# Source table in the weighted tail, target product in the message layer's head, node part of the output inside the message layer

**Trace summary.** One profiled execution on the slowest core, in us unless ns is written; L12 is line 12 of the kernel. 1 busy time (PEld: TensorE's weight loads), 2 busy tenths in 40 slices (PEclk: granted clock), 3 DMA queues, 4 the chain that ended last, 5 costly groups with the idle time before them and its releaser, 6 DMA issues. The chain is left out here.

```text
span 3468.7 us, 66919 instructions
## 1 busy us (share of the span) xinstructions
PE 3089.3 (89%) x24616; PEld 2676.8 (77%) x24616; DVE 1758.8 (51%) x5381; ACT 1285.8 (37%) x2184; POOL 2329.2 (67%) x2978
## 2 busy tenths in 40 slices
PE   1699999999799989978999998867999999999996
PEld 0477777777588768867777777757999999999996
DVE  6999994243433324346675765564333333333334
ACT  4655553010200000014665665543433333333333
POOL 3476663787677677856777777507777777777770
PEclk9799999999899989977999999966766776767665
DMA  4355556777667767751212221222222222222221
GB/s 157 137 193 184 184 186 225 258 270 263 211 238 276 256 235 243 278 160 37 47 44 47 47 47 43 84 77 45 46 45 44 46 45 46 44 46 46 45 45 31
DMA packets 162468, 433.59 MB, mean 125 GB/s; under 512 B 62937, under 2 KB 105090, under 8 KB 141798
## 3 DMA queue, kind: packets, MB, share of 16 engines
q1 hardware_dynamic: 91528, 303.37, 24.4%
q0 software_dynamic: 70624, 126.01, 15.3%
HBM read 335.70 MB, written 93.49 MB: 124 GB/s over the span
## 5 line engine op out<-in xcount | busy, mean ns | idle before, releaser
L1329 PE MATMUL ps<-arena 128*128 128x288 bf16 x7644 | 1102.7, 291 | 21.9 <-DVE arena L1112 21.9
L1984 POOL DMA_INDIRECT arena<-table,idx_all x832 | 792.9, 953 | 359.3 <-issue 253.1
L816 POOL DMA_INDIRECT work_all<-parts_dram,idx_all x768 | 822.9, 1072 | 236.7 <-POOL pause L814 205.6
L1329 PEld LDWEIGHTS ps<-arena 128*128 128x128 bf16 x7644 | 766.1, 100 | 220.0 <-DVE arena L1112 18.1
L1455 POOL DMA_INDIRECT arena<-table,idx_all x512 | 516.1, 1008 | 172.3 <-issue 152.8
L2157 PE MATMUL ps<-M,arena 96*128 96x96 f32 x1664 | 443.3, 366 | 32.0 <-DVE arena L2094 29.1
L2157 PEld LDWEIGHTS ps<-M,arena 96*128 96x128 f32 x1664 | 334.6, 249 | 34.0 <-issue 32.4
L2088 DVE COPY arena<-ps 80x1024 bf16<-80x1024 bf16 x104 | 71.4, 687 | 491.9 <-PE ps L2143 491.9
L1208 PE MATMUL ps<-arena,spare 128*128 128x245 bf16 x975 | 292.6, 307 | 29.5 <-ACT arena L872 19.1
L2159 PE MATMUL ps<-arena 80*128 80x96 bf16 x2496 | 303.6, 242 | 0.0
L872 ACT ACTIVATE arena<-ps 128x980 bf16<-128x980 f32 x234 | 231.4, 991 | 165.0 <-PE ps L1208 165.0
(11 more groups left out here) (383 smaller groups left out, 5155.5 us busy)
## 6 DMA issues: line engine op xcount, KB each, us to landing
arena<-blocks_dram SPq DMA_DIRECT2D x117, 1568.0 KB
blocks_dram<-arena SPq DMA_DIRECT2D x39, 1568.0 KB
arena<-table,idx_all POOLq DMA_INDIRECT x1344
parts_dram<-arena SPq DMA_DIRECT2D x28, 504.0 KB, 3.2
work_all<-parts_dram,idx_all POOLq DMA_INDIRECT x768
ea_dram<-arena SPq DMA_DIRECT2D x1, 4992.0 KB, 13.2
TAB<-ea_dram SPq DMA_DIRECT2D x13, 384.0 KB
arena<-ea_dram SPq DMA_DIRECT2D x1, 4992.0 KB, 14.6
```

Of the source, the lines that this page charges most:

```text
L816: eng.indirect_dma_start(out=gat_rows[kk % 3][:, u, :], out_offset=None, in_=parts_dram[:, :], in_offset=bass.IndirectOffsetOnAxis(ap=idx_ ...
L1329: last = nc.tensor.matmul(apply_ps[n % 2], blk[m % 3][:, b, :], Hs[:, b, :], start=b == 0, stop=b == NB - 1)
L1984: eng.indirect_dma_start(out=rows[g % NROW][:, u, :], out_offset=None, in_=table[:, :], in_offset=bass.IndirectOffsetOnAxis(ap=idx_all[:, ...
```

**Starting point.**

| what | value |
|---|---|
| median of 3 runs | 3462.83 us |
| profiled execution, its span | 3470.47 us, 3468.7 us |
| mean granted clock of PE | 0.862 |
| busy: PE, PEld | 3089.3 us (89%), 2676.8 us (77%) |
| busy: DVE, ACT | 1758.8 us (51%), 1285.8 us (37%) |
| busy: POOL | 2329.2 us (67%) |

**Computes.**

```python
# third layer (weighted): agg[v] = sum of affine[e] * x[src[e]]
out = concat(x, agg) @ mlp_w.T + mlp_b
x = layernorm(x + out)
# fourth layer; mlp(h) = batchnorm(relu(h @ W + b)) over all rows
node_feat = mlp(x, W_node)                      # 6250 x 96
edge_feat = mlp(edge_attr, W_edge)              # 106250 x 96
message   = mlp(concat(x[src], x[dst], edge_feat), W_msg)
agg = segment_sum(message, dst)
x = layernorm(x + agg + node_feat)
```

**Patch.**

- In the rounds, the memset ahead of each gather and the wait for it are gone.
- The weighted tail also makes the source table: PE's order is products 0 and 1, then per chunk the transposes of the finished X, result product c + 2, the source product. ACT copies both results, SP stores the table in the same block. DVE clears `aggX` and POOL sets the spare row of ones there.
- The block of node products is gone. The head of the message layer now makes the edge constants, turns X without the copy by ACT, does the target and node products and their stores, while POOL's gathers may start with the block. The degree row goes to row F of `aggX`.
- The sum of rT comes with the relu of L1843; squares, node batch norm and the scale's transpose run at groups 4 to 13 of the message loop; at groups 14, 16, ... 46 PE multiplies three tiles of node features and DVE adds them into X.
- In the final stage ACT sums one half of the columns, PE does one product per tile straight from `aggX` (97 rows), and ACT's copies are gone.

```diff
         for u in range(U):
-            if k or u:
-                nc.gpsimd.memset(pause[:, :], 0.0).then_inc(paused, 1)
-                eng.wait_ge(paused, kk * U + u - (r - 1))
             eng.indirect_dma_start(
                 out=gat_rows[kk % 3][:, u, :], out_offset=None, in_=parts_dram[:, :],
                 in_offset=bass.IndirectOffsetOnAxis(ap=idx_all[:, GFIRST + k, u:u + 1], axis=0)).then_inc(got[kk % 3], 16)
...
         xT = work[2]
+        newT = [work[0], work[2]]
+        p_T, p_xT, p_pmm, p_p, p_tab = sem("p_T"), sem("p_xT"), sem("p_pmm"), sem("p_p"), sem("p_tab")
...
+    eng.wait_ge(nd_read, NCH)
+    nc.gpsimd.memset(spare[F:F + 1, :], 1.0)
...
+    for c in range(NCH):
+        eng.wait_ge(p_p, c + 1)
+        eng.dma_start(table[c * CW:(c + 1) * CW, :].rearrange("(b p) f -> p b f", p=P), TAB[:, c * CB:(c + 1) * CB, :]).then_inc(p_tab, 16)
+    eng.wait_ge(p_tab, 16 * NCH)
...
+    def new_rows(c):
+        eng.wait_ge(p_T, c + 1)
+        if c >= 2:
+            eng.wait_ge(p_pmm, c - 1)
+        nc.scalar.activation(newT[c % 2][0:F, :], flat(ps45[0:F, 0:CB, :]), ACT.Copy).then_inc(p_xT, 1)
+    def source_operands(c):
+        eng.wait_ge(p_pmm, c + 1)
+        nc.scalar.activation(TAB[:, c * CB:(c + 1) * CB, :], ps67[:, 0:CB, 0:F], ACT.Copy).then_inc(p_p, 1)
...
-    for c in range(NCH):
-        stddev(eng, ttr[c % 2], s1r[c % 2], v1r[c % 2], c)
+    for c in range(NCH + 2):
+        if c < NCH:
+            stddev(eng, ttr[c % 2], s1r[c % 2], v1r[c % 2], c)
+        if 1 <= c <= NCH:
+            new_rows(c - 1)
+        if c >= 2:
+            source_operands(c - 2)
...
+    eng.wait_ge(nd_sum, NCH)
+    nc.vector.memset(aggT[:, :], 0.0)
...
-    for c in range(NCH):
+    def result_product(c):
...
+    def turn_result(c):
+        eng.wait_ge(nd_out, c + 1)
+        if c:
+            eng.wait_ge(p_xT, c)
+        for j in range(CB):
+            last = nc.tensor.transpose(ps45[0:F, j, :], X[:, c * CB + j, :], ident[:, :])
+        last.then_inc(p_T, 1)
+    def source_product(c):
+        eng.wait_ge(p_xT, c + 1)
+        if c:
+            eng.wait_ge(p_p, c)
+        for j in range(CB):
+            last = nc.tensor.matmul(ps67[:, j, 0:F], newT[c % 2][0:F, j * P:(j + 1) * P], mat("Wsrc"), start=True, stop=True)
+        last.then_inc(p_pmm, 1)
+    result_product(0)
+    result_product(1)
+    eng.wait_ge(er_relu, NG)
+    eng.wait_ge(eaT_sb, NG)
+    for c in range(NCH):
+        turn_result(c)
+        if c + 2 < NCH:
+            result_product(c + 2)
+        source_product(c)
...
-        with nc.Block() as block:
-@block.scalar
-def _(eng):
...
-    def load(c, r):
-        eng.wait_ge(p_T, c + 1)
-        eng.sem_inc(loop_gate, 1)
-        nc.scalar.activation(nodes[r], X[:, bass.ds(c * CB, CB), :], ACT.Copy).then_inc(p_in, 1)
...
-    def source_operands(c):
-        eng.wait_ge(p_pmm, c + 1)
-        eng.sem_inc(loop_gate, 1)
-        nc.scalar.activation(TAB[:, bass.ds(c * CB, CB), :], ps23[:, 0:CB, 0:F], ACT.Copy).then_inc(p_p, 1)
...
-        eng.wait_ge(p_q, c + 1)
-        for j in range(CB):
-            last = nc.tensor.matmul(ps45[:, j, 0:F], nodesT[r][0:F, j * P:(j + 1) * P], mat("Wdst"), start=True, stop=True)
-        last.then_inc(p_qmm, 1)
-        eng.wait_ge(p_p, c + 1)
-        for j in range(CB):
-            last = nc.tensor.matmul(ps23[:, j, 0:F], nodesT[r][0:F, j * P:(j + 1) * P], mat("Wsrc"), start=True, stop=True)
-        last.then_inc(p_pmm, 1)
-        eng.wait_ge(p_r, c + 1)
-        nc.tensor.matmul(ps6[0:F, :], mat("Wnode"), nodesT[r][0:F, 0:4 * P], start=True, stop=True)
...
-    eng.dma_start(spare[F:F + 1, 0:NP], degrow.rearrange("(a b) p -> a (b p)", a=1)).then_inc(f_deg, 16)
+    eng.wait_ge(p_split, 1)
+    for r in range(2):
+        eng.dma_start(qtable[NP + r * (P // 2):NP + (r + 1) * (P // 2), :], qpad[r * (P // 2):(r + 1) * (P // 2), :]).then_inc(m_q[r], 16)
+    for c in range(NCH):
+        eng.wait_ge(p_split, c + 2)
+        eng.dma_start(qtable[c * CW:(c + 1) * CW, :].rearrange("(b p) f -> p b f", p=P), qst3[c % 2]).then_inc(m_q[c % 2], 16)
+    for r in range(2):
+        eng.wait_ge(m_q[r], Q_STORED[r])
+    eng.dma_start(aggX[F:F + 1, 0:NP], degrow.rearrange("(a b) p -> a (b p)", a=1)).then_inc(f_deg, 16)
...
+    edge_constants("scalar", eng)
+    def node_rows(c):
+        eng.wait_ge(p_T, NCH + c + 1)
+        if c >= 2:
+            eng.wait_ge(p_mm, c - 1)
+        nc.scalar.activation(nodesT[c % 2][0:F, :], flat(psA[c % 2][0:F, 0:CB, :]), ACT.Copy).then_inc(p_xT, 1)
+    def node_features(c):
+        eng.wait_ge(p_mm, c + 1)
+        w = min(CW, N - c * CW) - 4 * P
+        if w < CW - 4 * P:
+            nc.scalar.activation(rT[:, c * CW + 4 * P + w:(c + 1) * CW], ps7[0:F, w:CW - 4 * P], ACT.Relu, bias=cvec("b_node"))
+        nc.scalar.activation(rT[:, c * CW:c * CW + 4 * P], ps6[0:F, :], ACT.Relu, bias=cvec("b_node"),
+                             accum_out=bcol(24 + 2 * c))
+        nc.scalar.activation(rT[:, c * CW + 4 * P:c * CW + 4 * P + w], ps7[0:F, 0:w], ACT.Relu, bias=cvec("b_node"),
+                             accum_out=bcol(25 + 2 * c)).then_inc(p_r, 1)
     for c in range(NCH):
-        w = min(CW, N - c * CW)
-        nc.scalar.activation(work[1][0:F, 0:w], rT[:, c * CW:c * CW + w], ACT.Square, accum_out=bn[:, 16 + c:17 + c]).then_inc(f_stat, 1)
-        eng.wait_ge(f_stat, c + 1)
-    batch_stddev(eng, 8, 1)
+        node_rows(c)
+        if c:
+            node_features(c - 1)
+    node_features(NCH - 1)
+    eng.wait_ge(p_r, NCH)
+    eng.wait_ge(m_q[0], Q_STORED[0])
...
+        def node_squares(c):
+            w = min(CW, N - c * CW)
+            eng.wait_ge(f_stat, k * NCH + c + 1)
+            nc.scalar.activation(sq_scratch[:, 0:w], rT[:, c * CW:c * CW + w], ACT.Square, accum_out=bcol(16 + c)).then_inc(f_stat, 1)
...
+            if NODE_SQ <= g < NODE_SQ + NCH:
+                node_squares(g - NODE_SQ)
+            if g == NODE_BN:
+                batch_stddev(eng, 8, nb_var, nb_sd, k)
...
+    eng.sem_inc(f_stat, 1)
+    nc.vector.memset(qpad, 0.0).then_inc(p_split, 1)
+    edge_constants("vector", eng)
+    eng.wait_ge(bn_pe, 2)
+    nc.vector.tensor_copy(bias_bc[:, :], ps45[:, 0, 0:F]).then_inc(p_q, 1)
+    eng.wait_ge(p_q, 1)
+    def target_operands(c):
+        hi, mid, lo = (qparts[c % 2][:, :, part, :] for part in range(3))
+        link = Chain(eng, p_link, c * 4, 4)
+        eng.wait_ge(p_qmm, c + 1)
+        link(nc.vector.tensor_tensor(qf, ps45[:, 0:CB, 0:F], bias_bc[:, :].unsqueeze(1).to_broadcast([P, CB, F]), ALU.add))
+        eng.sem_inc(p_q, 1)
+        eng.wait_ge(m_q[c % 2], c // 2 * 16 + 16)
+        link(nc.vector.tensor_copy(hi, qf))
+        link(nc.vector.tensor_tensor(qf, qf, hi, ALU.subtract))
+        link(nc.vector.tensor_copy(mid, qf))
+        link.done()
+        nc.vector.tensor_tensor(lo, qf, mid, ALU.subtract).then_inc(p_split, 1)
+        eng.wait_ge(p_split, c + 2)
+    for c in range(NCH):
+        target_operands(c)
     link = Chain(eng, k_link, 11, 4)
-    start_phase(link, aggT)
+    link(nc.vector.tensor_copy(iotak[:, :], iota0[:, :]))
+    link(nc.vector.tensor_copy(base_run[0:1, :], base_row[0:1, :]))
...
-    link(nc.vector.tensor_reduce(bcol(15), rT[:, 0:N], AX.X, ALU.add))
-    eng.wait_ge(f_stat, NCH)
-    link(nc.vector.tensor_reduce(bcol(23), bn[:, 16:16 + NCH], AX.X, ALU.add))
-    batchnorm(eng, link, bcol(15), bcol(23), N, "g_node", "beta_node", 8, 1)
-    link.done()
+    eng.wait_ge(m_q[1], Q_STORED[1])
...
+        def node_norm():
+            nlink = Chain(eng, nb_link, k * NB_LINKS, NB_LINKS)
+            nlink(nc.vector.tensor_reduce(bcol(15), bn[:, 24:24 + 2 * NCH], AX.X, ALU.add))
+            eng.wait_ge(f_stat, k * NCH + NCH + 1)
+            nlink(nc.vector.tensor_reduce(bcol(23), bn[:, 16:16 + NCH], AX.X, ALU.add))
+            batchnorm(eng, nlink, bcol(15), bcol(23), N, "g_node", "beta_node", 8, nb_var, nb_sd, k)
+            nlink(nc.vector.tensor_scalar(node_cols[:, 0:F], ident[0:F, 0:F], bcol(8), first_pass, ALU.mult, ALU.mult))
+            nlink(nc.vector.tensor_scalar(node_cols[:, F:F + 1], bcol(9), first_pass, None, ALU.mult))
+            return nlink
+        def node_add(i):
+            tiles = slice(i * NODE_TILES, min(NB, (i + 1) * NODE_TILES))
+            nc.vector.tensor_tensor(X[:, tiles, :], X[:, tiles, :], node_ps[(NODE_MM + 2 * i) % 2][:, 0:tiles.stop - tiles.start, :], ALU.add).then_inc(nf_add, 1)
...
+            if g - 1 in NODE_AT:
+                node_add(NODE_AT[g - 1])
...
+    edge_constants("tensor", eng)
+    def turn_nodes(c):
+        if c >= 2:
+            eng.wait_ge(p_xT, NCH + c - 1)
+        for j in range(CB):
+            last = nc.tensor.transpose(psA[c % 2][0:F, j, :], X[:, c * CB + j, :], ident[:, :])
+        last.then_inc(p_T, 1)
+    def products(c):
+        eng.wait_ge(p_xT, NCH + c + 1)
+        eng.wait_ge(p_q, c + 1)
+        for j in range(CB):
```

(95 more changed lines are left out.)

205 lines of the change are left out of this document (50 added, 155 removed).

**Outcome.** Faster: a run takes 0.9% less time than it did.

The changed kernel takes 3436.89 us in the median of 5 runs (3418.57 to 3450.21); with five runs of before (median still 3462.83) the ratio is 0.991 (95% interval 0.988 to 0.994), 26 us less. Predicted were 3440 (profiled 3447.5).

A forecast was written before the change was run, and what follows sets the result against it. POOL's gathers were taken to bound the message loop, PE the earlier layers' rounds. Final stage -22, pause -13 and loop start +12 were summed to -23 us: profiled 3447.5, median 3440; range 3415 to 3462.

The forecast's parts named there:

- Final stage, -22: Final stage: halved reduction -3.3, one product per tile in the first chunk -3.1, shorter chunks -15.9; sum -22 us.
- Pause, -13: Rounds of the earlier layers: without memset and wait between gathers, PE's waits for gathers shrink, 11.8 us in round 2; -13.
- the 1.4 each of rounds 3 and 4: Rounds 3 and 4: POOL is 1.4 us earlier at the first groups, so PE's waits shrink by 1.4 us in each.
- rival D: Rounds 2 to 4: gathers crowd out block loads, the pause's 13 us are lost, up to 3489 us; chance 0.09.
- Weighted tail: Weighted layer's tail: DVE stands still five times for turn and product, 5 x 5.03 = 25.2 us; last X at 2302.3.
- Clock: Weighted tail: PE's granted clock stays at 0.50, that is 1.2 GHz, as in the final stage.
- Head: Message layer's head, up to the last target operands: 14 + 8.4 + 1.8 + 6 x 4.74 = 52.6 us.
- my 8.4 us: Message layer's head: PE needs 8.4 us a chunk until its clock rises.
- rival A: Weighted tail: PE runs at 2.4 GHz; sum -39, 3424 us, or -54, 3409 with the head fast too; chance 0.20.
- POOL: +9.2 and +2.2: Message loop: POOL fills four buffers, stops until the first row addition, fifth group +9.2 us; next two additions +2.2.

The follow-up runs named there:

- e4: The changed kernel with each product of the final stage done twice, without ACT's copies: 3459.89 us, ratio to the kernel before 0.998.
- e5: The kernel before without ACT's two copies per chunk in the final stage, PE's work the same: 3475.54 us, ratio to before 0.999.
- e2: The changed kernel with PE's result products issued three chunks ahead instead of two in the weighted tail: 3417.33 us, ratio to before 0.988.
- r_after: The changed kernel run again, nothing altered, as base of the runs beside it: 3443.29 us, ratio to the kernel before 0.992.
- e6: The changed kernel without the node part inside the message loop, output lacking node features: 3441.95 us, ratio to the kernel before 0.992.

**Why the prediction was right, point by point.**

*Final stage, -22: -22.0, and by the mechanism.* First addition 6.4 us sooner after the stage's start (16.9 to 10.5) as 3.3 + 3.1 said, then 32.2 us for 47.9. What the prediction gave to copies and second product together, e4 and e5 divide: the second product bound.

*Pause, -13: -12.1.* The place was right and the make-up was not. In round 2, 3.7 us of the groups' 11.8 stayed. What made up for it in this pair of profiles was a wait for the single rows (4.4 to none) that comes and goes between executions, and 2 us of PE's own work at a higher clock; the 1.4 each of rounds 3 and 4 came to nothing that shows. That the sum came within 1 us is luck in part. No wait for a block load appeared, so rival D fell.

*Weighted tail: DVE held up five times.* Predicted 25.2 us; measured 5 x 4.75 = 23.8. The last rows of X came 61.5 us after the first product (before: 33.9), 27.6 later for my 25.2, since POOL's memset held DVE up 4.3 us: I had put it beside the tail at no cost. That sub-step was wrong. From the last X to the first gather it took 16.3 us, where source products, copies, store and barrier had been given 16.1.

*Clock.* In the tail 0.50 as forecast, but the prediction had compared it with a final stage in which PE also waits; in e2, with those waits of the tail gone, the clock rose. The Trainium skill (TensorE: Matmul & The Clock Gate, What's actually happening) has the clock follow how busy PE is; e2 agrees. In e4, where PE ran passes for 42 us without a gap in the final stage, the granted clock stayed 0.50, which this reading of "busy" does not give. The runs leave open why (PE's row and the window of e4):

```profile
3397.00 42.13 PE L2306 MATMUL ps<-work_all,aggX 97*128 97x96 f32 x196 [0.41 <-DVEq L2268]
```

```profile
3397.00:3439.10 42.10, 42.10 (x196) 41.88 (x196) 21.14 (x58) 17.49 (x90) 0.00 (x0) 0.50 0.14 37
```

*Head: the mis-sized term.* From the block's start to the end of the first row addition the prediction had 71.5 us (52.6, 10 and 8.9); from first gather to that point it took 60.9. The pieces: to the first target addition 10.3 for 14; then to the last target operand 32.3 (4.62 a chunk) for 38.6; then 18.3 for 18.9. The clock had risen 5 us into PE's turns, so no chunk went at my 8.4 us. That is the fast head that rival A added, without the fast tail that rival A rests on. In the eleven profiles with this head the clock rose 2.8 to 4.9 us into the turns nine times, after 12.5 us in e2 and after 19.4 in r_after. In r_after the first chunk did go slow, at 7.4 us, and the stretch took 66.4: the term depends on when the clock rises, which differs between executions. What decides it stays open.

*POOL: +9.2 and +2.2 (start of the fifth group, then the rest) against +1.8 and +1.2.* The stop on the full ring came, 15.7 us and not 30: the head was 10.7 shorter, and the 32 gathers ahead of it took 45.9 us for 40.2. The loop behind it kept its pace, and the node part in it was free (e6).

*Sum.* -12.1 + 1.3 + 3.0 - 22.0 = -29.8 in the profile for -23; the head, 10.7 us shorter than forecast, is the main part of the difference. The median moved 26 and came within 3 us of the forecast 3440, nearer than the profile by luck.
